# Second half of the first graph layer of a two-layer graph network: three one-pass products on split operands in place of one f32 product

**Trace summary.** The page is one execution under the profiler, slowest core; times in us unless marked ns, Lnnn a source line. Parts: engine busy times, 40 slices in busy tenths (PEclk is TensorE's granted clock), DMA queues, the critical chain, the costliest instruction groups (busy, mean ns, idle before and its releaser), DMA issues. The chain is left out here.

```text
span 6193.5 us, 96751 instructions
## 1 busy us (share of the span) xinstructions
PE 5310.3 (86%) x24446; PEld 4050.6 (65%) x24446; DVE 4117.4 (66%) x11541; ACT 2745.4 (44%) x4667; POOL 2564.9 (41%) x2652
## 2 busy tenths in 40 slices
PE   7998888756779999999999987588879975888798
PEld 6886666545668888888888876444448854444577
DVE  6878999732887777777777772277753322565566
ACT  5663333222335555555555552244447622444333
POOL 2223555456122333333333327677730076777100
PEclk7778999878999999999999998799999987999999
DMA  8991000056564444444444436588879865777799
GB/s 270 335 329 62 1 1 1 6 159 200 171 194 131 137 139 137 142 142 136 139 140 144 136 104 192 175 260 263 259 222 293 280 198 176 240 225 220 283 392 375
DMA packets 910028, 1147.02 MB, mean 185 GB/s; under 512 B 83012, under 2 KB 699890, under 8 KB 909942
## 3 DMA queue, kind: packets, MB, share of 16 engines
q1 hardware_dynamic: 493862, 595.62, 30.6%
q10 hardware_dynamic: 311232, 358.44, 16.6%
q0 software_dynamic: 104848, 192.04, 10.9%
HBM read 698.55 MB, written 514.00 MB: 196 GB/s over the span
## 5 line engine op out<-in xcount | busy, mean ns | idle before, releaser
L1726 POOL DMA_INDIRECT gi_a<-raw,all_dst_last x784 | 836.1, 1066 | 240.1 <-issue 234.7
L1328 POOL TENSOR_TENSOR gru_rstd<-gru_rstd,all_minus_half 128x4 f32<-128x4 f32 x98 | 102.5, 1046 | 1156.7 <-DVE gru_shift L1549 1156.7
L1038 PE MATMUL sg_total<-sg_msg,sg_same 128*128 128x256 f32 (+1 forms) x1176 | 375.0, 474 | 217.8 <-DMA sg_msg<-h,all_src_otherT 71.9
L1940 DVE TENSOR_TENSOR go_lin<-go_prod,go_wide 128x512 f32<-128x512 f32 x392 | 271.2, 692 | 378.7 <-PE go_prod L1925 374.3
L1319 POOL DMA_INDIRECT gru_c<-context,all_src_last x392 | 473.1, 1207 | 110.9 <-issue 105.1
L1829 DVE SCALAR_TENSOR_TENSOR gi_sum<-gi_a,gi_has,gi_r 128x256 f32<-128x256 f32 x784 | 328.5, 480 | 261.5 <-DMA gi_a<-raw,all_dst_last 247.4
L1443 ACT ACTIVATE gru_new<-gru_pre,gru_bias 128x512 f32<-128x512 f32 x196 | 142.0, 724 | 752.4 <-DVE gru_pre L1513 752.4
L1087 ACT COPY sg_out<-sg_total 128x256 f32<-128x256 f32 (+1 forms) x588 | 219.3, 373 | 556.2 <-PE sg_total L1038 540.0
L1038 PEld LDWEIGHTS sg_total<-sg_msg,sg_same 128*128 128x128 f32 x1176 | 258.3, 230 | 285.7 <-issue 213.9
L1901 ACT ACTIVATE go_aT<-go_yt,all_coef 128x512 f32<-128x512 f32 x392 | 296.4, 803 | 286.5 <-DMA go_yt<-yT 275.7
L1107 PEld LDWEIGHTS gi_turn<-all_ident,gi_sum 128*128 128x128 f32 x1568 | 178.1, 145 | 365.0 <-issue 303.4
(11 more groups left out here) (334 smaller groups left out, 14549.2 us busy)
## 6 DMA issues: line engine op xcount, KB each, us to landing
yT<-gi_y ACTq DMA_DIRECT2D x194, 512.0 KB
go_yt<-yT SPq DMA_DIRECT2D x194, 512.0 KB
raw<-sg_out SPq DMA_DIRECT2D x98, 512.0 KB
nrm_x<-in_x SPq DMA_DIRECT2D x97, 512.0 KB
h<-nrm_h ACTq DMA_DIRECT2D x97, 512.0 KB
hT<-nrm_hT SPq DMA_DIRECT2D x97, 512.0 KB
gru_hT<-hT SPq DMA_DIRECT2D x97, 512.0 KB
gru_x<-in_x SPq DMA_DIRECT2D x97, 512.0 KB
```

The costliest lines, as they stand in the source:

```text
L1038: pe.matmul(total[k][:, 0:W], same[s][:, k, :], msg[s][:, k, :], start=True, stop=True).then_inc(s_tot, 1)
L1726: pool.indirect_dma_start(a4[at.slot(4)][:, k, :], None, raw, bass.IndirectOffsetOnAxis(ap=edges.last[:, n:n + 1], axis=0), bounds_check=d ...
L1940: dve.tensor_tensor(lin[at.slot(2)][:, 2 * j:2 * j + 2, :], prod[at.slot(2)][j][:, :, :], wide[:, :, :], ALU.add).then_inc(s_lin, 1)
```

**Starting point.**

| | whole execution | first `gin_out_phase`, 4599.85 to 4951.00 us |
|---|---|---|
| measured time, median of 3 | 6201.6 us | |
| profiled execution: its time / its span | 6195.09 / 6193.5 us | 351.15 us |
| TensorE matmul busy | 5310.3 us (86%) | 350.46 us |
| TensorE weight load busy | 4050.6 us (65%) | 294.62 us |
| VectorE busy | 4117.4 us (66%) | 134.93 us |
| ScalarE busy | 2745.4 us (44%) | 241.62 us |
| GpSimd busy | 2564.9 us (41%) | 0.00 us |
| granted TensorE clock | 0.928 | 1.00 |
| DMA share, GB/s | 185 GB/s | 0.92, 284 GB/s |

**Reference program.**

```python
def _gin_conv(x, src, dst, n, W1, b1, gamma, beta, W2, b2):
    agg = jax.ops.segment_sum(x[src], dst, num_segments=n)
    h = x + agg
    h = jax.nn.relu(_batchnorm(h @ W1 + b1, gamma, beta))
    return jax.nn.relu(h @ W2 + b2)
...
h = _batchnorm(x, g0, b0)
h = _gin_conv(h, src, dst, n, W1a, b1a, g1, bt1, W1b, b1b)
h = jax.nn.relu(h)
h = _gin_conv(h, src, dst, n, W2a, b2a, g2, bt2, W2b, b2b)
```

**Patch.** For the first layer (`split = x1 is None`), the product is made of three one-pass products: upper x upper, lower x upper and upper x lower, where an upper part is a copy in the one-pass type (`float32r`) and a lower part is what the copy lost. VectorE makes the two parts of `w` once and the two parts of `aT` in every group, in two new pairs of buffers. ScalarE makes the last ReLU two groups behind instead of one, and both calls of the phase store three groups behind instead of two. VectorE makes the parts of one group and then the bias sums of the group before it. The second layer keeps its product and VectorE's order.

```diff
+        split = x1 is None
+        if split:
+            a_up, a_low = ([sp.sb(f"a_{n}{s}", [P, KC, ROWS], ONE_PASS) for s in range(2)] for n in ("up", "low"))
+            w_parts = [sp.sb(f"w_{n}", [P, KC, D], ONE_PASS) for n in ("up", "low")]
...
# ScalarE
                     if not at.below(2):
-                        act.wait_ge(s_prod, 2 * (g - 1))
+                        if split:
+                            act.wait_ge(s_low, g - 1)
+                        else:
+                            act.wait_ge(s_prod, 2 * (g - 1))
...
-                    if x1 is None and not at.below(1):
-                        relu(at.shift(-1))
-                    if not at.below(2):
-                        store(at.shift(-2))
+                    if split and not at.below(2):
+                        relu(at.shift(-2))
+                    if not at.below(3):
+                        store(at.shift(-3))
...
# TensorE
-                    pe.wait_ge(s_aT, KC * g + KC)
+                    if split:
+                        pe.wait_ge(s_low, g + 1)
+                    else:
+                        pe.wait_ge(s_aT, KC * g + KC)
...
                             for c in range(KC):
+                                if split:
+                                    node = slice((2 * j + k) * P, (2 * j + k + 1) * P)
+                                    ins = split_products(pe, prod[s][j][:, k, :], (a_up[s][:, c, node], a_low[s][:, c, node]),
+                                                         [p[:, c, :] for p in w_parts], c == 0, c == KC - 1)
+                                    continue
...
# VectorE
+                def parts(at):
+                    g, s = at.g, at.slot(2)
+                    dve.wait_ge(s_aT, KC * g + KC)
+                    if not at.below(2):
+                        dve.wait_ge(s_prod, 2 * (g - 1))
+                    dve.tensor_copy(a_up[s][:, :, :], aT[s][:, :, :]).then_inc(s_up, 1)
+                    dve.wait_ge(s_up, g + 1)
+                    split_lower(dve, a_low[s][:, :, :], aT[s][:, :, :], a_up[s][:, :, :]).then_inc(s_low, 1)
...
+                def step(at):
+                    if not split:
+                        total(at)
+                        return
+                    if not at.below(1):
+                        parts(at.shift(-1))
+                    if not at.below(2):
+                        total(at.shift(-2))
+                over_all(dve, NG, step, lead=8)
```

More of the change, by code:

```diff
@@ L1858, in gin_out_phase @@
         wide = sp.sb("wide", [P, 2, D])
+        split = x1 is None
+        if split:
+            a_up, a_low = ([sp.sb(f"a_{n}{s}", [P, KC, ROWS], ONE_PASS) for s in range(2)] for n in ("up", "low"))
+            w_parts = [sp.sb(f"w_{n}", [P, KC, D], ONE_PASS) for n in ("up", "low")]
+            s_up, s_low, s_wup, s_wlow = (sp.sem(n) for n in ("up", "low", "wup", "wlow"))
         prod = [[sp.ps(f"prod{s}{j}", [P, 2, D]) for j in range(2)] for s in range(2)]
@@ L1902, in step @@
                                        scale=coef[:, 0, c:c + 1]).then_inc(s_aT, 1)
-                    if x1 is None and not at.below(1):
-                        relu(at.shift(-1))
-                    if not at.below(2):
-                        store(at.shift(-2))
+                    if split and not at.below(2):
+                        relu(at.shift(-2))
+                    if not at.below(3):
+                        store(at.shift(-3))
                 over_all(act, NG, step, lead=8)
[L1908 to L1911, removed]
+                store(end.shift(-2))
+                for d in (-1, 0):
+                    if split:
+                        relu(end.shift(d))
+                    store(end.shift(d))
                 for s in range(4):
@@ L1916, in _ @@
             def _(pe):
+                if split:
+                    pe.wait_ge(s_wlow, 1)
                 def step(at):
                     g, s = at.g, at.slot(2)
-                    pe.wait_ge(s_aT, KC * g + KC)
+                    if split:
+                        pe.wait_ge(s_low, g + 1)
+                    else:
+                        pe.wait_ge(s_aT, KC * g + KC)
                     if not at.below(2):
@@ L1932, in _, with total @@
                 dve.wait_ge(s_w, 32)
-                def step(at):
+                if split:
+                    dve.tensor_copy(w_parts[0][:, :, :], w[:, :, :]).then_inc(s_wup, 1)
+                    dve.wait_ge(s_wup, 1)
+                    split_lower(dve, w_parts[1][:, :, :], w[:, :, :], w_parts[0][:, :, :]).then_inc(s_wlow, 1)
+                def parts(at):
[6 more added lines that the diff above has]
+                    split_lower(dve, a_low[s][:, :, :], aT[s][:, :, :], a_up[s][:, :, :]).then_inc(s_low, 1)
+                def total(at):
                     g, s = at.g, at.slot(4)
@@ L1948, in step @@
                                                  in1=x4[s][:, :, :], op0=ALU.max, op1=ALU.add).then_inc(s_o, 1)
-                over_all(dve, NG, step)
+                def step(at):
[7 more added lines that the diff above has]
+                over_all(dve, NG, step, lead=8)
+                if split:
+                    parts(end)
+                    total(end.shift(-1))
+                    total(end)
 class Edges:
```

**Outcome.** Faster: a run takes 0.86% less time than it did.

The changed kernel takes 6148.69 us (median of four runs, 6143.73 to 6155.7) against 6201.68 us before (6192.29 to 6210.2): ratio 0.9914, 95% interval 0.9903 to 0.9926, which is 46 to 60 us less. The medians differ by 53.0 us.

The account below looks back on a forecast made before the run. TensorE set the pace before; after, TensorE and VectorE would be nearly level at 3.25 us a group. 0.32 us less times 98 is 31 us, about 5 us given back: 26 us less, 6176 us, between 6158 and 6203 us.

Parts of the forecast that it names:

- TensorE at 2.9 to 3.1 us: First-layer products: 24 one-pass products a group, each estimated at 0.12 to 0.13 us, take TensorE 2.9 to 3.1 us.
- The copy of 1024 elements: VectorE's added copy in each group: estimated at 0.7 us from 355 ns for 392 elements.
- VectorE's sum: VectorE's work per first-layer group: subtraction, copy, wait and two bias sums, less some overlap, 3.1 to 3.3 us.
- the 3.25 us a group: Expected time of a first-layer group after the change: 0.32 us less, times 98, 31 us off the path.
- possible third limit: Transfers, at share 0.95 and 294 GB/s, could become limiting, as 3.25 us a group asks for about 10% more.
- what the longer pipeline gives back: One store and one sum later, plus the first parts, were to cost about 5 us of the gain.
- the 26 us that were forecast: Net gain expected for the whole kernel: 31 us from the groups less about 5 us given back.
- sixteen instructions of 0.223 us: TensorE's group before the change, read as 16 matmul instructions of 0.223 us, 3.57 us, with TensorE setting the pace.
- The strongest way to the other side: VectorE's copy takes 1.2 us, operations cost full durations plus waits: 3.9 us a group, 6237 us; slower outcome 0.12.

**Why the prediction was right in direction and half in size.**

The main cause: a 128x256 f32 product cost TensorE two instructions of 0.216 us, 0.43 us in all, and the three one-pass products in its place cost 3 x 0.12 = 0.36 us. TensorE's work of a group of 512 nodes fell from 3.45 to 2.88 us. Since VectorE now needs 3.07 us for copy, subtraction and two sums, the group takes 3.07 us instead of 3.58 us; 98 times 0.5 is the 49 us that the products' stretch lost (351.15 to 301.65 us). That VectorE is the limit was shown from both sides: with a third of the products left out the kernel took 6145.43 us, within 4 us of the changed kernel's 6148.69, and with half of the subtraction left out it took 6133.53 us and 2.88 us a group.

**Right: the direction, and which engines come out nearly level.** The forecast put TensorE at 2.9 to 3.1 us (measured 2.88) and VectorE at 3.1 to 3.3 us (measured 3.07); both came out just under their ranges, and in the order that was forecast. The copy of 1024 elements, estimated at 0.7 us from a copy of 392 elements in another phase, took 0.683 us. The Trainium skill, "VectorE: DVE Perf Modes", section on the perf-mode tier table, gives an fp32 copy within SBUF twice the rate of an fp32 operation on two tensors. This case comes near it, with 683 ns against 1225 ns for the same 1024 elements, 1.8 times; the copy here ends in `float32r`, which that table doesn't name.

**Wrong: VectorE's sum, and with it the 3.25 us a group.** The 3.25 us stand on VectorE's sum, the larger of the two. The forecast added up 1.15 us for the subtraction, 0.7 for the copy, 0.1 for the wait of the subtraction on it, and 1.38 for two bias sums, less 0.1 for overlap. That gives 3.23 us. It measured 3.07 us. The subtraction's 1.15 us held. The copy with the wait took 0.72 and not 0.8 us, as the subtraction starts 0.04 us after the copy ends; the sums took 1.20 and not 1.28 us, as each of the two lasts 0.682 us (0.692 in the forecast) and ends 0.08 us after the next operation has begun, while the forecast counted one overlap. Of the 0.18 us a group, 18 us in all, these two terms make 0.16 us; the rest lies between the sum, 3.23, and the 3.25 us that were forecast.

The forecast also named the transfers as a possible third limit, because they showed a DMA share of 0.95 at 294 GB/s and a group at 3.25 us asks for 10% more. It put no price on them. They weren't a limit: the changed kernel moved 343 GB/s in the same stretch with no engine waiting for a load, and with half of the subtraction left out 364 GB/s. The trace of the kernel before had already shown more, 388 GB/s in the second call of the phase.

**Wrong by a little: what the longer pipeline gives back.** The forecast charged 5 us. The phase start became 1.9 us longer (9.4 to 11.3 us from the first bias load to the first product) and the end didn't grow (2.7 and 2.5 us from the last product to the last store). With the 26 us that were forecast, the 18 us of VectorE's sum and these 3 us, 47 of the phase's 47.5 us are accounted for. Even with 3.07 us a group, the forecast's own 5 us would have put the kernel at 6157.6 us, at the lower end of its range. The medians differ by 53.0 us, 5.5 us more than the phase in the two traces. Against the median of the 13 later runs of the kernel before, 6198.59 us, the difference is 49.9 us. Both lie in the interval of 46 to 60 us; what part of the 5.5 us is real stays open.

**Missed: part of the gain is the order, not the products.** The forecast read 3.57 us a group as the cost of sixteen instructions of 0.223 us, with TensorE busy for 99.80 of 100 us. This didn't move its number, which was 3.57 us less the new group. With whole f32 products and only ScalarE's order changed (last ReLU two groups behind, stores three), a group took 3.45 us, the phase 10.8 us less and the kernel 6190.95 us against 6198.59 us (ratio 0.9973 to 0.9992). So about 0.1 us a group went to the old order. The waits point to a ring, a closed chain in which each step waits for the one before: sums, last ReLU, next `aT`, next product. From 4620 to 4900 us ScalarE waited 84.9 us for the sums and the weight loads 6.3 us for `aT`, and with the later order neither wait is there; since the stores moved as well, the ring's share isn't shown by itself. The loss doesn't show as idle time of TensorE, because the profile models the ends of matmuls: each lasts 383 ns in it, while the starts lie 223 ns apart. The Trainium skill, "Perfetto Trace Analysis", section Identifying the Most-Contended Engine, says that the busy share of matmuls isn't a good measure of how close a kernel is to its limit, because they are pipelined, and names the share of weight loads, beside the work done as a share of the peak, instead. The rows agree as far as they go: matmuls showed 99.80 and 100.00 of 100 us while weight loads went from 83.95 to 88.04 us once the ring was gone. The level itself depends on the kind of product, for TensorE-bound one-pass products showed 100.00.

**The two parts can't be added up singly.** The order alone brought 10.8 us of the phase. One-pass products with VectorE's new order but ScalarE's old one cost 224 us (6422.5 us in one run): ReLU, `aT`, copy, subtraction and sums followed each other in a ring of 5.77 us. Together they brought 47.5 us; on top of the order the products brought 36.7 us (352.1 to 315.4 us). Splitting gave VectorE a place ahead of the product as well as behind it, and of the two orders that were run, the ReLU two groups behind is the one in which ScalarE makes the next `aT` while VectorE works. VectorE's order was not varied.

The strongest way to the other side, VectorE at 3.9 us a group by full durations and a wait on each, didn't come: its independent operations start 0.07 to 0.08 us before the one ahead ends (subtraction 1.22 us long, 1.15 us from start to start).

**What to carry to other kernels.**

Work out each engine's group by distances from start to start, at every border between two operations, and forecast the largest of the sums: two terms of VectorE's that were 0.08 us too large made 16 us here. Judge the transfers by whether an engine waits for a load, and by what the same kernel moves elsewhere, rather than by their busy share. When work moves to an engine that already stands behind the bottleneck, draw the chain of waits through both of its places first: an order one group later decided between 3.07 and 5.77 us here. A TensorE busy share near 100% can hide a ring; compare the distance between its instructions with that of the same instruction elsewhere.

**What the runs showed of the hardware that was not expected.**

The DMA share went above 1 without an engine waiting for a load: 1.04 at 364 GB/s with half of the subtraction left out, in a phase where 0.95 at 294 GB/s had looked nearly full. In the second call of the phase, in the kernel before, the share was 1.07 at 388 GB/s, and there ScalarE did wait for loads, in 91 places for 227.5 us. First the stretch (length, busy of TensorE, weight load, VectorE, ScalarE, GpSimd, clock, DMA share, GB/s), then the wait (us in total, times, longest):

```profile
5800.00:6187.00 387.00, 360.88 (x1560) 289.04 (x1559) 252.93 (x292) 146.20 (x193) 0.00 (x0) 1.00 1.07 388
```

```profile
ACT go_aT L1901 <- DMA go_yt<-yT: 227.5, 91, 3.2
```

So the share alone doesn't tell the two cases apart; the wait does.

With one-pass products and ScalarE's old order TensorE's granted clock fell to 0.86 of full speed over the phase (0.50 from 4750 to 4752 us); matmuls stood 0.21 us apart in one group and 0.12 in the next, the lower and the higher of its two levels (1.2 and 2.4 GHz). TensorE was busy for 358.40 of 550 us there, with gaps of up to 2.8 us. With a third of the products left out and gaps of up to 0.9 us (194.91 of 275 us busy) it kept 1.00. The low clock cost that run nothing that the waits show: from 4620 to 4900 us VectorE waited for no product.
